# A fused decoder block on eight cores: order of the first sums and transposes, loads from two queues, value blocks moved forward, output in two column halves

## The chip, the cores and the metric

The kernel runs on the eight NeuronCores of one Trainium2 chip. Each core works on two of sixteen sequences, independently of the others. The metric is the device time of the slowest core in microseconds (us). A core has five engines that work side by side: TensorE (PE, matmuls and transposes; PEld is its loading of weights), VectorE (DVE), ScalarE (ACT), GpSimd (POOL) and SyncE (SP), which here only issues DMAs. They wait for one another through semaphores.

## The reference

Three sublayers follow one another, each added to the stream x (16 x 64 x 256, float32), each fed with a layer norm of x:

```
x = x + bitlinear(attention(bitlinear(LN(x), w_qkv)), w_proj)      # 16 heads of 16, causal
x = x + cross_attention(LN(x), ctx)                                # 16 heads of 128, RMS norm of q and k
x = x + base(LN(x)) + shared_low_rank(LN(x)) + routed_low_rank(LN(x))   # 6 experts, best 2
```

A bitlinear quantises its input row by row (round to 127 steps of the row's largest magnitude) and its weight to -1, 0, 1 by the mean magnitude of the whole weight:

```
s  = 127 / max|x| ;  xq = round(x*s)/s
sw = 1 / mean|w|  ;  wq = clip(round(w*sw), -1, 1)/sw
```

So no projection can start before all of w_qkv has been read and its magnitudes summed. In the last sublayer the output is y = c_rs * (gate-weighted low rank part) + y_own, where y_own = base part * norm factor + x + bias.

## The kernel before

Each core holds its two sequences as 128 rows (partitions) by 256 columns. Everything is issued by hand: one program per engine, and the order of the work on an engine is the order in which the program is written. Semaphores alone tie the engines together.

**Loads.** SP issues, in this order, the three pieces of the self attention's weights (w_raw 0, 1, 2 for q, k, v, L297), the context, Wk in two halves, w_proj, Wv in two halves, Wo, Wq and the weights of the last sublayer. ScalarE's queue issues x (L380), ahead of its table load.

**First sums.** `weight_magnitudes(i)` (L383) on ScalarE takes magnitudes of a piece and accumulates them in a column of `wsum`; of piece 2 it takes 256 of the 512 columns, VectorE the other 256 (L627), after it has quantised x (xq, L623). TensorE adds `wsum` over the partitions with a matmul against ones (L961). From the total VectorE makes the thresholds and the ternary weights (`below`, `ternary`). TensorE's `warm` (L844) is a matmul of zeros whose result nobody reads, a filler: 14 stand at the start, 6 between x's transposes (L955) and the sums' matmul, 8 behind it, 4 in the tail ahead of the gate's transpose.

**Cross attention.** Four blocks each of keys (c0 to c3), values (v0 to v3) and channel-wise keys (k0 to k3, L876), and eight value outputs (o0 to o7, `value_outputs`, L892: a pair of heads' values times Wo) are written into PSUM banks and read out by ScalarE (`read`) or VectorE (`late_read_out`). The list RING gives the order in which three banks are filled in turn; a fill waits until the third fill before it was read. The list LATE (o1 p0 o3 o4 o6) does this with two banks, and the first two of it wait for reads of the queries (`late_claim`, L262). GpSimd squares the keys (`keys_squared`, L351) and scales them (`keys_scaled`, L358); VectorE sums the squares (`key_squares`, L570). The heads are handled in two halves: `query_squares` and `query_rms` give the norm of the queries, `cross_largest` and `cross_shift` the shift b_shift (L750), `cross_numerators` (ScalarE, L431) the exponentials, `cross_probs` (VectorE, L756 to L758) the probabilities Pb, `probs_by_key` (TensorE, L936) their transposes p0 and p1, and `cross_output` (TensorE, L944) the product with the value outputs.

**Tail.** VectorE makes the gate (L819) and c_rs, GpSimd adds the bias to x (x2b, L375), TensorE transposes the gate (L1136), VectorE multiplies it with the low rank part (hwT, L826) and makes y_own (L829), TensorE multiplies hwT with low_sb (L1138), VectorE makes y (L835), and SP stores it in one DMA (L316).

## Time and profile before

| | |
|---|---|
| time, three runs | 66.9 us median (66.87 to 67.2) |
| the profiled execution | 66.99 us, of which the slowest core's span is 65.2 |
| spans of the cores | 64.1 to 65.2 us |
| busy share of the span | PE 85%, PEld 59%, DVE 57%, ACT 46%, POOL 21% |
| chain that ended last | PE 49%, DVE 26%, ACT 9%, DMA 7%, issue 4% |
| DMA | 8.38 MB, mean 129 GB/s, nearly all in the first 31 us |
| loads, us from issue to landing | w_raw 5.0 (median of three), x 4.3, Wk 9.1, w_proj 9.7 |

The span runs from the first to the last instruction on a core; the rest of the execution's time lies around it. No engine is busy all the time: TensorE's 85% hold the fillers, and the chain passes from one engine to another. So what a change is worth is read where it acts: which engine waits there, and which strand of work ends that wait.

### The profile page before, as it was taken

The page shows a single profiled execution, that of the slowest core. Times are in us where ns is not written, and L with a number is a line of the kernel's source. Part 1 is how long each engine was busy: PE and PEld are TensorE (multiplying, and loading weights), DVE is VectorE, ACT ScalarE, POOL GpSimd, SP SyncE. Part 2 cuts the span into 40 slices and gives each one's busy share as a digit, 9 for nine tenths or more (in the row PEclk, how much of TensorE's full clock was granted, in tenths as well). Part 3 has the DMA queues.
Part 4 walks back from the last instruction along what each step waited for, and adds up shares of the span by engine and source line. Part 5 has one row for each costly group of instructions (what it writes and reads, how often), then busy time and mean ns, then how long its engine had stood idle before and what let it go on. Part 6 is the DMA issues. An engine that isn't in the chain of part 4 may idle for free.

```text
span 65.2 us, 1502 instructions; the slowest of 8 cores (64.1 to 65.2 us)
## 1 busy us (share of the span) xinstructions
PE 55.5 (85%) x568; PEld 38.8 (59%) x568; DVE 37.0 (57%) x115; ACT 30.2 (46%) x91; POOL 13.4 (21%) x37
## 2 busy tenths in 40 slices
PE   2999299879989965989999999894899999989730
PEld 1333053647757954979999998590665566438210
DVE  4008909984968989740893474039925403487540
ACT  2503920350797263650369659994675063034100
POOL 6880000000046920089019100000000000000400
PEclk9999999999999999999999999999999999999997
DMA  0498978988998999982000000000000000000002
GB/s 0 89 346 230 252 163 334 412 239 244 344 342 279 324 342 347 322 325 88 15 0 5 10 0 0 0 0 0 0 0 10 0 0 0 0 0 0 0 0 80
DMA packets 3302, 8.38 MB, mean 129 GB/s; under 512 B 496, under 2 KB 1120, under 8 KB 3296
## 3 DMA queue, kind: packets, MB, share of 16 engines
q1 hardware_dynamic: 3152, 8.17, 39.4%
q10 hardware_dynamic: 144, 0.13, 0.6%
q8 instruction: 4, 0.07, 0.4%
q14 instruction: 2, 0.02, 0.1%
HBM read 8.17 MB, written 0.13 MB: 127 GB/s over the span
## 4 chain that ended last, share of the span: by engine, by line
PE 49%; DVE 26%; ACT 9%; DMA 7%; issue 4%; DVEq 0%; ACTq 0%
PE bank L903 9%; PE bank L892 8%; DMA x_sb<-x 7%; PE bank L944 6%; ACT Pb L431 5%; PE bank L867 4%; PE bank L844 3%; PE bank L876 2%; PE bank L1001 2%; ACT kgT L410 2%; DVE wpT L553 2%; DVE minus L538 2%; PE bank L936 2%; PE bank L912 2%; PE bank L922 2%
## 5 line engine op out<-in xcount | busy, mean ns | idle before, releaser
L844 PE MATMUL bank<-warm_in 128*128 128x512 bf16 x39 | 11.9, 458 | 1.2 <-DVE warm_in L590 1.2
L844 PEld LDWEIGHTS bank<-warm_in 128*128 128x128 bf16 x39 | 4.3, 116 | 6.8 <-issue 3.7
L903 PE MATMUL bank<-xc2T,Wq_sb 128*128 128x128 f32 x64 | 7.9, 277 | 0.2 <-issue 0.2
L892 PE MATMUL bank<-Wo_sb,vT 128*64 128x256 f32 x64 | 7.9, 384 | 0.0
L351 POOL TENSOR_TENSOR k_sq<-k_tok 128x512 f32<-128x512 f32 x4 | 4.7, 1188 | 14.5 <-ACT k_tok L404 14.5
L903 PEld LDWEIGHTS bank<-xc2T,Wq_sb 128*128 128x128 f32 x64 | 7.5, 192 | 0.4 <-issue 0.3
L431 ACT ACTIVATE Pb<-bank,b_shift,q_ss 128x64 f32<-128x64 f32 x16 | 6.3, 403 | 0.9 <-DVE b_shift L750 0.9
L375 POOL TENSOR_TENSOR x2b<-x,bias_sb 128x256 f32<-128x256 f32 x1 | 0.7, 725 | 24.6 <-DVE gate L819 24.6
L358 POOL TENSOR_TENSOR k_tok<-k_tok,k_ss 128x512 f32<-128x512 f32 x4 | 4.1, 1040 | 7.8 <-DVE k_ss L532 7.8
L892 PEld LDWEIGHTS bank<-Wo_sb,vT 128*64 128x64 f32 x64 | 4.2, 137 | 2.2 <-issue 0.5
L588 DVE COPY VWo<-bank 128x512 f32<-128x512 f32 x4 | 2.7, 686 | 3.6 <-PE bank L892 3.6
L855 PE MATMUL bank<-Wk_sb,ctxT_sb 128*128 128x256 f32 x16 | 4.5, 398 | 0.0
L412 ACT ACTIVATE VWo<-bank 128x512 f32<-128x512 f32 x4 | 2.4, 592 | 4.5 <-PE bank L892 4.5
L867 PE MATMUL bank<-ctxT_sb,Wv_sb 128*128 128x128 f32 x32 | 4.4, 277 | 0.0
L570 DVE TENSOR_REDUCE k_ss<-k_sq 128x4 f32<-128x512 f32 x4 | 2.7, 678 | 2.5 <-POOL k_sq L351 2.5
L726 DVE COPY qT<-bank 128x512 f32<-128x512 f32 x4 | 2.8, 688 | 2.4 <-PE bank L903 2.4
L867 PEld LDWEIGHTS bank<-ctxT_sb,Wv_sb 128*128 128x128 f32 x32 | 4.0, 191 | 0.1
L944 PE MATMUL bank<-VWo,PTb 128*64 128x256 f32 x32 | 3.8, 382 | 0.0
L404 ACT ACTIVATE k_tok<-bank 128x512 f32<-128x512 f32 x4 | 2.4, 591 | 1.9 <-PE bank L855 1.9
L431 ACT ACTIVATION_READ_ACCUMULATOR Pb<-bank,b_shift,q_ss 128x1 f32 x16 | 3.2, 203 | 0.0
L410 ACT ACTIVATE kgT<-bank,g 128x512 f32<-128x512 f32 x4 | 2.7, 680 | 0.9 <-PE bank L876 0.9
L944 PEld LDWEIGHTS bank<-VWo,PTb 128*64 128x64 f32 x32 | 2.2, 137 | 1.4 <-DVE VWo L588 0.4
(180 smaller groups left out, 94.7 us busy)
## 6 DMA issues: line engine op xcount, KB each, us to landing
Wo_sb<-Wo SPq DMA_DIRECT2D x4, 512.0 KB, 15.3
Wq_sb<-Wq SPq DMA_DIRECT2D x4, 512.0 KB, 15.5
Wk_sb<-Wk SPq DMA_DIRECT2D x2, 512.0 KB, 9.1
Wv_sb<-Wv SPq DMA_DIRECT2D x2, 512.0 KB, 11.9
w_raw<-w_selfT SPq DMA_DIRECT2D x3, 256.0 KB, 5.0
ffn_sb<-ffn_w SPq DMA_DIRECT2D x1, 374.0 KB, 16.6
wp_raw<-w_projT SPq DMA_DIRECT2D x1, 256.0 KB, 9.7
bias_sb<-ffn_bias SPq DMA_DIRECT2D x1, 131.0 KB, 16.8
```

Source lines behind the costliest of these rows:

```text
L351: pool.tensor_tensor(k_sq[:, chunk(j), :], k_tok[:, chunk(j), :], k_tok[:, chunk(j), :], ALU.mult).then_inc(k_sq_r, 1)
L358: pool.tensor_tensor(k_tok[:, chunk(j), :], k_tok[:, chunk(j), :], by_head(k_ss[:, 5, chunk(j)], CH, XD), ALU.mult).then_inc(k_scaled, 1)
L410: act.activation(flat(kgT[:, chunk(i), :]), src, ACT.Identity, scale=g[:]).then_inc(ring_read, 1)
L431: last = act.activation(Pb[:, h, :], pair[t][:, (h - t * HP) * SEQ:(h - t * HP + 1) * SEQ], ACT.Exp, bias=b_shift[:, h:h + 1], scale=q_ss[ ...
L570: dve.tensor_reduce(k_ss[:, 0, chunk(i)], k_sq[:, chunk(i), :], AX.X, ALU.add).then_inc(k_ss_r, 1)
L726: dve.tensor_copy(flat(qT[:, chunk(j), :]), at[j % 2][:]).then_inc(qT_r, 1)
L844: pe.matmul(to[:], warm_in[:, 0:P], warm_in[:], start=True, stop=True)
L855: last = pe.matmul(ring_bank(f"c{i}")[:, to], ctxT_sb[:], Wk_sb[:, i * CH * XD:(i + 1) * CH * XD][:, to], start=True, stop=True)
L867: last = pe.matmul(ring_bank(f"v{i}")[:, q * P:(q + 1) * P], Wv_sb[:, h * XD:(h + 1) * XD], ctxT_sb[:], start=True, stop=True)
L892: last = pe.matmul(dst[halves[q], b * DIM:(b + 1) * DIM], vT[:, 2 * hp + q, halves[b]], Wo_sb[:, 2 * hp + q, :], start=True, stop=True)
L903: last = pe.matmul(at[j % 2][:, q * P:(q + 1) * P], Wq_sb[:, j, k, q * XD:(q + 1) * XD], xc2T[:, k, :], start=k == 0, stop=k == KT - 1)
L944: last = pe.matmul(small[halves[b], 0:DIM], PTb[:, hp, halves[b]], VWo[:, hp, b, :], start=hp == 0, stop=hp == HP - 1)
```

## The change

1. **Loads.** x and w_raw 1 go from SP, w_raw 0 and 2 from ScalarE's queue.
2. **Sums.** ScalarE takes 160 columns of piece 2, VectorE 352. The sums' matmul stands ahead of x's transposes, with 17 fillers ahead of it and none between.
3. **TensorE.** values(1) ends before the transposes of oq, the later value blocks move up by one, value_outputs(0) stands ahead of the first queries; value_outputs 1 and 2 move up one place each. RING has o0 behind v3. late_claim of o1 waits for three reads of queries and not four.
4. **GpSimd.** keys_squared(3) comes ahead of keys_scaled(0).
5. **ScalarE.** v3 and o0 are read before keys_rms(1); o2 is read ahead of the second half's exponentials.
6. **VectorE.** o1 is read and cross_probs(0) done before query_rms(1), and cross_largest(1) and cross_shift(1) follow.
7. **Tail.** The four fillers ahead of the gate's transpose go. The last matmul, y and its store are made in two halves of 128 columns, the left stored by SP, the right from ScalarE's queue; SP waits for both.

```diff
-WARM_UP = 14
-WARM_SUMS = 6
+WARM_UP = 17
+ACT_SHARE = 160
-        RING = "c0 c1 c2 c3 v0 v1 v2 v3 k0 k1 k2 k3 o0 o2 o5 p1 o7".split()
+        RING = "c0 c1 c2 c3 v0 v1 v2 v3 o0 k0 k1 k2 k3 o2 o5 p1 o7".split()
-                pe.wait_ge(qT_r, CHUNKS)
+                pe.wait_ge(qT_r, CHUNKS - 1 + n)
...
-            for i in range(3):
-                sp.dma_start(w_raw[:, i], w_selfT[i]).then_inc(ld_self[i], 16)
+            sp.dma_start(x_sb[:], x).then_inc(ld_x, 16)
+            sp.dma_start(w_raw[:, 1], w_selfT[1]).then_inc(ld_self[1], 16)
...
-            sp.dma_start(out, y[:]).then_inc(stored, 16)
+            sp.dma_start(out[:, 0:P], y[:, 0:P]).then_inc(stored, 16)
             sp.wait_ge(stored, 16)
+            sp.wait_ge(stored_right, 16)
...
             keys_squared(2)
+            keys_squared(3)
             keys_scaled(0)
             keys_scaled(1)
-            keys_squared(3)
...
-            act.dma_start(x_sb[:], x).then_inc(ld_x, 16)
+            for i in (0, 2):
+                act.dma_start(w_raw[:, i], w_selfT[i]).then_inc(ld_self[i], 16)
...
-                n = DIM if i == 2 else KT * DIM
+                n = ACT_SHARE if i == 2 else KT * DIM
...
+            read("v3")
+            read("o0")
             keys_rms(1)
-            read("v3")
...
-            read("o0")
+            read("o2")
             cross_numerators(1, 0, 4)
-            read("o2")
...
+            act.wait_ge(y_r, 2)
+            act.dma_start(out[:, P:DIM], y[:, P:DIM]).then_inc(stored_right, 16)
...
-            dve.tensor_reduce(wsum[:, 3:4], w_raw[:, 2, 1, :], AX.X, ALU.add,
+            dve.tensor_reduce(wsum[:, 3:4], flat(w_raw[:, 2])[:, ACT_SHARE:KT * DIM], AX.X, ALU.add,
...
+            late_read_out("o1")
             query_mean_squares(1)
+            cross_probs(0)
             query_rms(1)
             cross_largest(1)
             cross_shift(1)
-            cross_probs(0)
-            late_read_out("o1")
...
-            dve.scalar_tensor_tensor(y[:], pair[0][:, 0:DIM], c_rs[:], y_own[:], ALU.mult, ALU.add).then_inc(y_r, 1)
+            for side in range(2):
+                cols = slice(side * P, (side + 1) * P)
+                dve.wait_ge(y_mm, side + 1)
+                dve.scalar_tensor_tensor(y[:, cols], pair[side][:, 0:P], c_rs[:], y_own[:, cols], ALU.mult,
+                                         ALU.add).then_inc(y_r, 1)
...
-            warm(4)
-            pe.matmul(pair[0][:, 0:DIM], hwT[:], low_sb[:], start=True, stop=True).then_inc(y_mm, 1)
+            for side in range(2):
+                pe.matmul(pair[side][:, 0:P], hwT[:], low_sb[:, side * P:(side + 1) * P], start=True,
+                          stop=True).then_inc(y_mm, 1)
```

TensorE at the start, before and then after. `warm_in` is the filler, `wsum,ones` the sums' matmul, `ident_b,xq` x's transposes, `xqT,wqkT` the first projection:

```order
L844 MATMUL bank<-warm_in 128x512 x14
L955 MATMUL bank<-ident_b,xq 128x128 x2
L844 MATMUL bank<-warm_in 128x512 x6
L961 MATMUL bank<-wsum,ones 128x4
L844 MATMUL bank<-warm_in 128x512 x8
L971 MATMUL bank<-xqT,wqkT 128x128 x8
```

```order
L851 MATMUL bank<-warm_in 128x512 x17
L962 MATMUL bank<-wsum,ones 128x4
L966 MATMUL bank<-ident_b,xq 128x128 x2
L851 MATMUL bank<-warm_in 128x512 x8
L977 MATMUL bank<-xqT,wqkT 128x128 x8
```

The sums' matmul has moved ahead of the transposes, and the six fillers between them are gone.

TensorE from the self attention's output to the first queries, before and then after. `ctxT_sb,Wv_sb` are value blocks (four matmuls each), `ident_b,oq` the transposes of oq, `ident,xc` those of xc2, `xc2T,Wq_sb` the queries, `Wo_sb,vT` a value output:

```order
L867 MATMUL bank<-ctxT_sb,Wv_sb 128x128 x4
L1057 MATMUL bank<-ident_b,oq 128x128 x2
L867 MATMUL bank<-ctxT_sb,Wv_sb 128x128 x2
L1063 MATMUL bank<-wpT,oqT 128x256 x2
L867 MATMUL bank<-ctxT_sb,Wv_sb 128x128 x6
L1073 MATMUL bank<-ident,xc 128x128 x2
L867 MATMUL bank<-ctxT_sb,Wv_sb 128x128 x2
L903 MATMUL bank<-xc2T,Wq_sb 128x128 x8
L867 MATMUL bank<-ctxT_sb,Wv_sb 128x128 x2
```

```order
L874 MATMUL bank<-ctxT_sb,Wv_sb 128x128 x8
L1064 MATMUL bank<-ident_b,oq 128x128 x2
L874 MATMUL bank<-ctxT_sb,Wv_sb 128x128 x2
L1070 MATMUL bank<-wpT,oqT 128x256 x2
L874 MATMUL bank<-ctxT_sb,Wv_sb 128x128 x6
L1080 MATMUL bank<-ident,xc 128x128 x2
L899 MATMUL bank<-Wo_sb,vT 64x256 x4
L910 MATMUL bank<-xc2T,Wq_sb 128x128 x8
```

Two value blocks and not one stand ahead of oq's transposes, and a value output stands where half a value block stood. Further on, behind the transposes of the first probabilities (`ident,Pb`), two value outputs stand and not three.

VectorE in the second half of the cross attention, before and then after. `qT` is a read of queries, `q_ss` the norm (mean squares, then the root in three steps), `b_mx` and `b_shift` maximum and shift, `b_rs` and `Pb` the probabilities, `VWo` and `PTb` reads of value outputs and of p0:

```order
L726 COPY qT<-bank 128x512
L730 TENSOR_SCALAR q_ss<-bank,b_eps 128x8
L528 SCALAR_TENSOR_TENSOR q_ss<-q_ss 128x8
L530 TENSOR_TENSOR q_ss<-q_ss 128x8
L532 SCALAR_TENSOR_TENSOR q_ss<-q_ss 128x8
L742 TENSOR_REDUCE b_mx<-bank 128x8
L750 SCALAR_TENSOR_TENSOR b_shift<-b_mx,q_ss 128x8
L756 RECIPROCAL b_rs<-b_tot 128x8
L758 TENSOR_TENSOR Pb<-Pb,b_rs 128x512
L588 COPY VWo<-bank 128x512
L588 COPY PTb<-bank 128x512
L588 COPY VWo<-bank 128x512
```

```order
L730 COPY qT<-bank 128x512
L592 COPY VWo<-bank 128x512
L734 TENSOR_SCALAR q_ss<-bank,b_eps 128x8
L760 RECIPROCAL b_rs<-b_tot 128x8
L762 TENSOR_TENSOR Pb<-Pb,b_rs 128x512
L532 SCALAR_TENSOR_TENSOR q_ss<-q_ss 128x8
L534 TENSOR_TENSOR q_ss<-q_ss 128x8
L536 SCALAR_TENSOR_TENSOR q_ss<-q_ss 128x8
L746 TENSOR_REDUCE b_mx<-bank 128x8
L754 SCALAR_TENSOR_TENSOR b_shift<-b_mx,q_ss 128x8
L592 COPY PTb<-bank 128x512
L592 COPY VWo<-bank 128x512
```

The first half's probabilities and the read of o1 have moved ahead of the second half's root, maximum and shift.

## Rows read from the trace of the kernel before

**Rows 1.** Spans of the cores: span, mean granted clock.

```profile
core 3: 65.2 us, clock 0.994
...
core 4: 65.0 us, clock 0.991
```

**Rows 2.** Timeline, core 3, first 10 us: start, duration, engine, line, operation, idle time before.

```profile
0.74 1.31 SPq L297 DMA_DIRECT2D w_raw<-w_selfT  x3
...
1.19 5.75 PE L844 MATMUL bank<-warm_in 128*128 128x512 bf16 x14 [1.19 <-DVE warm_in L590]
...
5.11 0.43 DVE L595 BATCH_NORM_STATS2 a_st<-x_sb 128x6 f32<-128x256 f32 x1 [3.44 <-DMA x_sb<-x]
...
7.86 0.41 DVE L627 TENSOR_REDUCE wsum<-w_raw 128x1 f32<-128x256 f32 x1
...
7.91 0.19 ACT L389 ACTIVATION_READ_ACCUMULATOR w_abs<-w_raw 128x1 f32 x1
...
9.28 0.41 PEld L961 LDWEIGHTS bank<-wsum,ones 128*128 128x128 f32 x2
```

**Rows 3.** Timeline, core 3, around the oq transposes and first queries.

```profile
23.04 0.60 ACT L404 ACTIVATE k_tok<-bank 128x512 f32<-128x512 f32 x1 [1.52 <-PE bank L855]
...
24.41 0.35 DVE L697 TENSOR_SCALAR o_up<-o_sb,o_sc 128x256 f32<-128x256 f32 x1
...
25.15 0.28 PE L1057 MATMUL bank<-ident_b,oq 128*128 128x128 bf16 x2 [1.26 <-DVE oq L699]
...
28.65 2.02 PE L903 MATMUL bank<-xc2T,Wq_sb 128*128 128x128 f32 x16 [0.17 <-issue]
...
31.11 0.69 DVE L570 TENSOR_REDUCE k_ss<-k_sq 128x4 f32<-128x512 f32 x1 [2.55 <-POOL k_sq L351]
```

**Rows 4.** Timeline, core 3, second half's root to the first probabilities.

```profile
43.63 0.17 DVE L528 SCALAR_TENSOR_TENSOR q_ss<-q_ss 128x8 f32<-128x8 f32 x1 [0.52 <-ACT q_ss L425]
...
43.66 1.04 PE L892 MATMUL bank<-Wo_sb,vT 128*64 128x256 f32 x8
...
44.84 0.17 DVE L750 SCALAR_TENSOR_TENSOR b_shift<-b_mx,q_ss 128x8 f32<-128x8 f32 x1
...
45.89 0.66 PE L936 MATMUL bank<-ident,Pb 128*128 128x128 f32 x4 [1.20 <-DVE Pb L758]
...
46.59 0.69 DVE L588 COPY PTb<-bank 128x512 f32<-128x512 f32 x1
```

**Rows 5.** Chain of waits, core 3: start, duration, engine, output, line, count.

```profile
41.69 1.55 ACT Pb L431 x8
...
45.15 0.70 DVE Pb L758
...
46.55 2.74 PE bank L892 x24
...
54.49 1.75 PE bank L944 x16
...
60.42 0.86 PE bank L844 x4
```

**Rows 6.** Timeline, core 3, tail.

```profile
60.65 0.72 POOL L375 TENSOR_TENSOR x2b<-x,bias_sb 128x256 f32<-128x256 f32 x1 [24.61 <-DVE gate L819]
...
62.59 0.48 DVE L835 SCALAR_TENSOR_TENSOR y<-bank,c_rs,y_own 128x256 f32<-128x256 f32 x1 [0.40 <-PE bank L1138]
...
63.10 0.35 SPq L316 DMA_DIRECT2D out<-y  x1
```

**Rows 7.** Timeline, core 4, third weight piece and the sums' weight load.

```profile
7.73 0.42 ACT L389 ACTIVATE w_abs<-w_raw 128x256 bf16<-128x256 f32 x1 [0.23 <-DMA w_raw<-w_selfT]
...
9.09 0.41 PEld L961 LDWEIGHTS bank<-wsum,ones 128*128 128x128 f32 x2
```

**Rows 8.** Groups by line and shape, VectorE: count, busy us, mean ns, idle before.

```profile
L553 DVE SCALAR_TENSOR_TENSOR wpT<-wp_raw,above_at,minus 128x512 bf16<-128x512 f32 x1 | 1.3, 1340 | 0.1
...
L553 DVE SCALAR_TENSOR_TENSOR wvT<-w_raw,above_at,minus 128x512 bf16<-128x512 f32 x1 | 0.7, 740 | 0.0
```

More of the change, by code:

```diff
@@ L205, in decoder_block @@
         ld_wq = [sem(f"ld_wq{i}") for i in range(CHUNKS)]
-        stored = sem("stored")
+        stored, stored_right = sems("stored stored_right")
         warm_r, wzero_r = sems("warm_r wzero_r")
@@ L951, in _ @@
             warm(WARM_UP)
+            pe.wait_ge(ones_r, 1)
+            pe.wait_ge(wsum_r, 3)
+            pe.wait_ge(wsum_half_r, 1)
+            pe.matmul(small[:, 0:4], ones[:], wsum[:, 0:4], start=True, stop=True).then_inc(wtot_mm, 1)
             pe.wait_ge(ident_b_r, 1)
@@ L956, in _ @@
             last.then_inc(xq_tp, 1)
-            warm(WARM_SUMS)
-            pe.wait_ge(ones_r, 1)
-            pe.wait_ge(wsum_r, 3)
-            pe.wait_ge(wsum_half_r, 1)
-            pe.matmul(small[:, 0:4], ones[:], wsum[:, 0:4], start=True, stop=True).then_inc(wtot_mm, 1)
             warm(WARM_TERNARY, pair[0])
@@ L1052, in _ @@
             values(0)
+            values(1)
             pe.wait_ge(oq_r, 1)
@@ L1058, in _ @@
             last.then_inc(oq_tp, 1)
-            values(1, (0,))
+            values(2, (0,))
             pe.wait_ge(oqT_r, 1)
@@ L1064, in _ @@
             last.then_inc(proj_mm, 1)
-            values(1, (1,))
-            values(2)
+            values(2, (1,))
+            values(3)
             pe.wait_ge(low_r, 2)
@@ L1074, in _ @@
             last.then_inc(xc2_tp, 1)
-            values(3, (0,))
+            value_outputs(0)
             pe.wait_ge(x1_r, 1)
@@ L1078, in _ @@
             queries(0)
-            values(3, (1,))
             keys_by_channel(0)
@@ L1088, in _ @@
             keys_by_channel(3)
-            value_outputs(0)
+            value_outputs(1)
             query_squares(1)
             cross_scores(1)
-            value_outputs(1)
+            value_outputs(2)
             probs_by_key(0)
-            value_outputs(2)
             value_outputs(3)
```

5 lines of the change are left out of this document (2 added, 3 removed).

## The prediction, made before the changed kernel had run

> **What bounds the kernel now.** I read the spans by core first, then the chain of waits in order of time, then the timeline around every place where that chain passes through a part that the change touches. The slowest core is core 3 with 65.2 us, core 4 follows with 65.0 [rows 1]. The profiled execution took 66.99 us, so 1.79 us lie outside the span; the median of the three runs shown, 66.9, is 0.09 less. All sums below are made against 66.99.
>
> At the start two strands meet in the weight sums. x lands, VectorE normalises and quantises it from 5.11 us and then sums half of the third weight piece from 7.86 to 8.27; ScalarE ends its own sums at 8.10 [rows 2]. The sums' matmul could therefore start near 8.3, yet its weight load starts at 9.28 [rows 2], because x's transposes and six fillers stand ahead of it. Everything on VectorE up to the scores hangs on that matmul.
>
> In the middle VectorE is the bound until the oq transposes: TensorE stands idle 1.26 us ahead of 25.15 [rows 3]. From 28.65 TensorE has work in a row up to the third chunk of the keys, then ScalarE leads (key reads and exponentials), then VectorE: its chain from the second half's reciprocal root at 43.63 to the shift at 44.84, and only then the first half's probabilities at 45.15. TensorE waits 1.20 us for these at 45.89 [rows 4]. From there on it works almost without a gap to the end of the cross attention at 56.24, so a microsecond taken from TensorE there is a microsecond of the end [rows 5].
>
> In the tail four fillers take 0.86 us on the chain at 60.42 [rows 5], while VectorE's gate was made before GpSimd, which waits for it, starts at 60.65 [rows 6].
>
> **The start.** Fillers 14 to 17, the other 6 go, the sums' matmul comes first. VectorE's share grows from 256 to 352 columns: 0.41 us in proportion is 0.57, so it ends at 7.86 + 0.57 = 8.43 and not 8.27; ScalarE's share falls from 256 to 160 columns and ends before 8.10. With 0.05 us of signalling the weight load starts at 8.48, against 9.28: a gain of 0.8 on core 3. Do 17 fillers block it? Fourteen took 5.75 us from 1.19 [rows 2], 0.41 each, so 17 would end at 8.2; at the 0.43 us of a filler at the slow pace it is 8.5. They just fit, and cost 0.05 at most. x's transposes now follow the sums; their result is wanted only by the first projection, for which VectorE must first turn the sums into thresholds and ternary weights (three operations of half a microsecond and more), so they are covered. If the eight fillers behind them delay that projection by 0.1, VectorE does not feel it, since it hangs on the second one.
>
> The loads: SP issued three weight pieces in 1.31 us [rows 2]. Now x and piece 1 go from SP, pieces 0 and 2 from ScalarE's queue, so piece 2 is issued 0.43 earlier and SP reaches everything behind it 0.43 earlier. x still runs beside piece 0, so I leave its landing where it was. The loss is piece 1: it is now beside piece 2 and can land as late. On core 3 there is slack. On core 4, piece 2 landed only at 7.73 and the weight load started at 9.09 [rows 7]; if both pieces land at 7.73 there, ScalarE needs one whole piece and the short one, some 0.6 + 0.5, the load starts at 8.9, and the gain is only 0.2. Core 4 (65.0 - 0.2) would then be the slowest and the gain of the kernel 0.4. Between 0.4 and 0.8 I take 0.7, nearer to core 3's rows, which is the slowest and waited for x.
>
> The Trainium skill (DMA: Bandwidth & Descriptors, "Issuing engines are not separate DMA queues") says that DMAs of several engines share the same 16 DMA engines and that issuing from two only saves issue time. By that rule nothing but the 0.43 us of issue is won; with or without it my sum is the same, because I count no bandwidth.
>
> **TensorE's order from 22 to 30 us.** One whole block of values moves ahead of the oq transposes, where TensorE idles 1.26 us [rows 3]; the block costs about 0.9 and fits. The last block of values thus ends before the transposes of xc2, and the first value output (0.91, from 2.74 for three [rows 5]) takes the place of its two halves (0.9 together) around the first queries. The queries start 0.45 later than at 28.65 and the key transposes behind them at the same time as before: gain nothing here, but one value output is already paid. Value outputs 1 and 2 each move up one place, and behind the first half's probabilities only two stand and not three: 2.74/3 = 0.91 us less ahead of the cross output.
>
> GpSimd squares the fourth key chunk before it scales the first two. VectorE waited for that chunk until 31.11 [rows 3] and read the first queries only after it; it will read them near 31.1. TensorE has the same work in the same order up to ScalarE's exponentials, so this gain is not on the chain; if it were, it would be up to 1 us. The cost lies elsewhere: the chunk is there at 23.64 (the read at 23.04 for 0.60), and GpSimd's 1.04 us now fall on VectorE's oq chain, over the scaling at 24.41 [rows 3]. That such work can collide is shown by wpT's instruction, 1.34 us beside GpSimd's squares against 0.74 for the same operation and size alone [rows 8]. So the cost is between 0 (most operations beside GpSimd show their usual time) and 0.6, the whole of that difference; I take 0.2, nearer to the end that most rows show.
>
> The Trainium skill (SBUF — State Buffer, "Who interferes with whom") says that GpSimd and VectorE share a port pair as an exclusive lock, taken by VectorE operations with two inputs in SBUF and by tensor_scalar in its fast modes. The trace agrees for the first kind: wpT has two inputs in SBUF and took 1.34 us and not 0.74. By that rule the scaling at 24.41 would stand until GpSimd ends near 24.7, 0.3 us, and by the rows alone perhaps nothing.
>
> **VectorE's order from 41 to 50 us.** The first half's probabilities (reciprocal and product, an estimated 0.2 + 0.70 [rows 5]) come ahead of the second half's root, as soon as ScalarE's eighth exponential ends at 43.24 [rows 5]. They are done near 44.15, and not 45.85. Step by step for TensorE: value output 2 runs 43.66 to 44.70 [rows 4] (it was number 1), the probabilities' transposes follow at 44.70 instead of 45.89, gain 1.19; with the 0.91 from above 2.10 us ahead of the first cross output. The price: root, maximum and shift, from 43.63 to 45.01, move 0.5 later to 45.5. Who waits? ScalarE's second exponentials, 1.55 us for four [rows 5]: 45.5 + 3.1 = 48.7, which is no later than before, since ScalarE's read of o2 is no longer in their midst, where it waited until TensorE had filled that bank behind 46.55; now o2 is full at 44.70. VectorE's read of PTb (0.69 [rows 4]) starts at 45.5, ends at 46.25, and value output 4 that needs its bank begins at 46.3: it just fits. Its read of o3 ends at 47.0, before the cross output at 47.2. The second probabilities are ready at 49.65, their transposes stand behind three value outputs and a cross output, near 50.0, and do not wait. I take 2.05 for the stretch. If the delay of 0.5 were on the chain, the stretch would give 1.5; if every one of these fits failed, 1.0, which is the gain of ScalarE's strand alone.
>
> **The tail.** Without the four fillers TensorE transposes the gate at 60.55 and not at 60.42 + 0.86 = 61.28. But y_own needs GpSimd's x2b, 60.65 + 0.72 = 61.37 [rows 6], which nothing shortens: y_own starts at 61.4 and ends 0.48 later (y's duration, the same size [rows 6]) at 61.88. The two half matmuls are done by then (61.1 + 0.7). y's halves, 128 columns each: between 0.24 (half of 0.48) and 0.48; I take 0.33, so the right half ends at 62.53, before 62.59 + 0.48 = 63.07. That is 0.55. The store: 63.10 to the end of the span at 65.2 are 2.1 us [rows 6]. The left half goes 0.3 earlier from SP, the right one from ScalarE's queue. Half the bytes could save up to 0.2, the second queue could cost 0.1; I take 0.05. Tail: 0.6, between 0.2 and 0.9.
>
> The Trainium skill (DMA: Bandwidth & Descriptors, "Rules for kernel authors") speaks against cutting a transfer in two: the parts share the engines and gain nothing. By it the tail would be 0.55, from VectorE and the fillers only; if the whole of y had stayed in one store it would be about 0.45.
>
> **Sum.** 0.7 + 2.05 - 0.2 + 0.6 = 3.15; 66.99 - 3.15 = 63.84, so 63.8 us, 4.7% less.
>
> **Rivals.**
> - *The middle gives half.* VectorE's strand (shift 0.5 later, then reads of PTb and o3) or ScalarE's reads hold TensorE; the stretch gives 1.0: 64.9 us. For it: value output 4 has 0.05 us to spare. Against it: each later step has some tenths. Chance 0.17.
> - *The start gives nothing*, because piece 1 lands behind piece 2's share of the queues or x lands later beside it; 66.99 - 2.45 = 64.5. For it: core 4's wait for the third piece [rows 7]. Against it: core 3 has the larger span and x as its strand. Chance 0.13.
> - *More than counted.* Both ends of the start and the tail, no collision on GpSimd, a first query read that helps: 0.8 + 2.1 + 0.9 = 3.8, 63.2 us. Chance 0.10.
> - *Slower than before.* TensorE drops to the lower of its two clock levels because the 10 fillers are gone. Place: from the sums' matmul to the first queries, 9.3 to 28.65. TensorE has 49% of the chain by the page, 9 us of these 19; at half the clock they take 9 more, 63.8 + 9 = 72.8 us. It decides once 3.2 us are added, a third of that stretch. For it: fillers at 0.41 us in the first microseconds show what the low level costs. Against it: the granted clock is 0.99 or more over the span [rows 1], and TensorE stood idle from 6.94 (1.19 + 5.75) until xq was made, and now it is idle less. Chance 0.03.
> - *The change does nothing measurable*, as the strands of other engines take over all of it (66.9). Chance 0.02.
>
> Forecast 63.8 with 0.55, its own range 63.4 to 64.3. The range that holds 8 in 10 reaches to the first two rivals: 63.1 to 65.2. Faster than before by over 0.5% (about what a measurement of this kernel can tell from no change): 0.95; within it 0.02; slower 0.03.
>
> **What would show it.** The sums' weight load at 8.3 to 8.6 on the slowest core; no idle time over 0.4 us ahead of the oq transposes; the first queries about 0.4 later and the keys' transposes level once the start's gain is taken off; the probabilities' transposes directly behind a value output; the exponentials of the second half in one row of eight; y_own released by GpSimd's x2b. I am wrong if a wait for PTb's or o3's read stands ahead of a value or cross output, if the cores' first weight sums are ended by a DMA, or if the stores take over 2.2 us.

## The result, and the profile after

| | before | after |
|---|---|---|
| time, median | 67.05 us (66.87 to 67.38, four runs) | 63.69 us (63.46 to 63.82, four runs) |
| profiled execution / span of its slowest core | 66.99 / 65.2 | 63.78 / 62.0 |
| busy share, PE / DVE / ACT / POOL | 85 / 57 / 46 / 21% | 86 / 62 / 49 / 22% |
| chain that ended last | PE 49, DVE 26, ACT 9, DMA 7, issue 4% | PE 49, DVE 21, DMA 10, ACT 9, issue 4% |

The ratio is 0.949, with a 95% interval of 0.944 to 0.954. The time was forecast as 63.8. Executions in which a single core ran some 2 us longer at a mean granted clock of 0.97 (seven of the 32 of the kernel before that ran beside the experiments, none of the ten of the changed kernel) are left out of the ratios, and two experiments have no ratio because too few of theirs were comparable.

The profile of after, spans by core (span, mean granted clock); it answers [rows 1]:

```profile
core 1: 61.2 us, clock 1.000
...
core 6: 62.0 us, clock 1.000
```

Every core is 2.1 to 3.6 us shorter than before, 3.0 in the median, and 1.78 us lie outside the span, as before (1.79). So the gain is inside the cores, and it can be cut into stretches between events that every core passes. The first row ends where VectorE reads the weight sums (before L632, after L636), the last row is the tail from the start of x2b. The six stretches between are equal on all eight cores to 0.02 us, so one core stands for all. The last row ends with the landing of the store and differs between cores (4.51 to 4.62 before, 4.13 to 4.29 after):

| from, to | before, core 3 | after, core 6 | gained | forecast |
|---|---|---|---|---|
| start to sums read | 9.82 | 9.18 | 0.64 | 0.7 |
| to oq's transposes | 15.33 | 15.46 | -0.13 | -0.2 |
| to first queries | 3.50 | 3.84 | -0.34 | -0.45 |
| to third read of the channel-wise keys | 9.61 | 9.13 | 0.48 | 0.45 |
| to transposes of the first probabilities | 7.63 | 6.37 | 1.26 | 1.19 |
| to x with the cross attention added | 10.38 | 9.51 | 0.87 | 0.91, less 0.05 |
| to GpSimd's x2b | 4.38 | 4.38 | 0 | 0 |
| to the end of the span | 4.55 | 4.13 | 0.42 | 0.6 |

The sum is 3.20, and 65.2 - 62.0 is 3.2.

**The start.** The chain of waits of after, core 6 (start, duration, engine, output, line, count):

```profile
1.17 6.46 DMA w_raw<-w_selfT
...
7.64 1.05 ACT w_abs L391 x4
```

The chain up to 7.6 us is now a DMA: piece 1 of the weights, issued by SP behind x. In the kernel before the chain ran over x and VectorE [rows 2]. The timeline of after, core 6, tells it from both sides (start, duration, engine, line, operation, idle time before and its releaser):

```profile
1.19 5.86 PE L851 MATMUL bank<-warm_in 128*128 128x512 bf16 x17 [1.19 <-DVE warm_in L594]
...
4.87 0.43 DVE L599 BATCH_NORM_STATS2 a_st<-x_sb 128x6 f32<-128x256 f32 x1 [3.20 <-DMA x_sb<-x]
...
7.64 0.63 ACT L391 ACTIVATE w_abs<-w_raw 128x512 bf16<-128x512 f32 x1 [0.80 <-DMA w_raw<-w_selfT]
7.83 0.52 DVE L631 TENSOR_REDUCE wsum<-w_raw 128x1 f32<-128x352 f32 x1
...
8.75 0.30 PEld L962 LDWEIGHTS bank<-wsum,ones 128*128 128x128 f32 x2 [2.20 <-issue]
8.78 0.36 PE L962 MATMUL bank<-wsum,ones 128*128 128x4 f32 x2 [1.74 <-ACT w_abs L391]
...
9.18 0.16 DVE L636 TENSOR_REDUCE wtot<-bank 128x1 f32<-128x4 f32 x1 [0.82 <-PE bank L962]
```

VectorE's share ends at 8.35, ScalarE's at 8.69, because ScalarE stood 0.80 us until piece 1 had landed. The seventeen fillers are over by 7.05 and block nothing.

The same, core 1 of after, whose strand is x:

```profile
4.55 0.43 DVE L599 BATCH_NORM_STATS2 a_st<-x_sb 128x6 f32<-128x256 f32 x1 [2.88 <-DMA x_sb<-x]
...
8.36 0.16 DVE L636 TENSOR_REDUCE wtot<-bank 128x1 f32<-128x4 f32 x1 [0.54 <-PE bank L962]
```

From x's first step to the sums' read are 3.81 us here, against 4.71 on core 3 before (5.11 in [rows 2] to 9.82) and 4.70 or 4.71 on the other seven. So a core whose strand is x gains 0.90 behind x, and core 6 with 4.31 got 0.40 of it; the other 0.50 went into the wait for piece 1. All eight cores of this profile show such a wait on ScalarE, of 0.18 to 1.43 us.

**Around oq.** The timeline of after, core 6, for [rows 3]:

```profile
23.07 1.04 POOL L352 TENSOR_TENSOR k_sq<-k_tok 128x512 f32<-128x512 f32 x1 [0.50 <-ACT k_tok L406]
...
23.77 0.48 DVE L701 TENSOR_SCALAR o_up<-o_sb,o_sc 128x256 f32<-128x256 f32 x1
...
24.64 0.29 PE L1064 MATMUL bank<-ident_b,oq 128*128 128x128 bf16 x2 [0.50 <-DVE oq L703]
...
30.63 0.69 DVE L730 COPY qT<-bank 128x512 f32<-128x512 f32 x1 [0.30 <-PE bank L910]
```

TensorE's idle time ahead of oq's transposes is 0.50 and not 1.26: the moved value block lies in it. GpSimd's squares now run beside the scaling o_up, up to its last 0.14 us (23.07 + 1.04 = 24.11, and o_up ends at 24.25); it takes 0.48 and not 0.35. The first queries are read as soon as they are there, 0.30 behind VectorE's work, where VectorE waited 2.55 us for GpSimd.

**The probabilities.** The timeline of after, core 6, for [rows 4]:

```profile
43.98 0.66 PE L943 MATMUL bank<-ident,Pb 128*128 128x128 f32 x4
...
44.75 0.68 DVE L592 COPY PTb<-bank 128x512 f32<-128x512 f32 x1
44.87 0.40 ACT L433 ACTIVATE Pb<-bank,b_shift,q_ss 128x64 f32<-128x64 f32 x1 [0.17 <-DVE b_shift L754]
...
46.44 1.49 PEld L951 LDWEIGHTS bank<-VWo,PTb 128*64 128x64 f32 x16 [0.23 <-DVE VWo L592]
46.46 1.93 PE L951 MATMUL bank<-VWo,PTb 128*64 128x256 f32 x16
...
49.18 0.66 PE L943 MATMUL bank<-ident,Pb 128*128 128x128 f32 x4
```

TensorE transposes the first probabilities without an idle time (1.20 before), then makes two value outputs and goes on with the cross output. The weight load of that waits 0.23 for the read of o3, the matmul itself does not. ScalarE's second row of exponentials starts at once behind the shift and is not broken by a read.

**The tail.** The timeline of after, core 6, for [rows 6]:

```profile
57.87 0.72 POOL L376 TENSOR_TENSOR x2b<-x,bias_sb 128x256 f32<-128x256 f32 x1 [23.95 <-DVE gate L823]
...
58.27 0.29 DVE L830 TENSOR_TENSOR hwT<-bank,hT 112x128 f32<-112x128 f32 x1 [0.28 <-PE bank L1140]
...
58.71 0.48 DVE L833 SCALAR_TENSOR_TENSOR y_own<-bank,c_nw,x2b 128x256 f32<-128x256 f32 x1
59.29 0.61 DVE L841 SCALAR_TENSOR_TENSOR y<-bank,c_rs,y_own 128x128 f32<-128x128 f32 x2
59.67 0.35 SPq L316 DMA_DIRECT2D out<-y  x1
59.94 0.35 ACTq L525 DMA_DIRECT2D out<-y  x1
```

From x2b's start to hwT are 0.40 us, against 0.85 before (60.65 in [rows 6] to 61.50). y_own starts 0.12 behind x2b's end (58.59), as forecast in kind. y ends at 59.90, 2.03 behind x2b's start, where it ended 2.42 behind it.

### The profile page after: what moved, and what is told of

Same layout as the page of the kernel before. It is cut to its first block, busy times and chain, and to the rows that moved or that the text cites. A ratio compares the mean times of both kernels' runs of the same rounds, so it can differ in the third digit from the quotient of the medians.

```text
span 62.0 us, 1494 instructions; the slowest of 8 cores (61.2 to 62.0 us)
## 1 busy us (share of the span) xinstructions
PE 53.6 (86%) x562; PEld 38.0 (61%) x563; DVE 38.3 (62%) x116; ACT 30.5 (49%) x91; POOL 13.5 (22%) x37
## 4 chain that ended last, share of the span: by engine, by line
PE 49%; DVE 21%; DMA 10%; ACT 9%; issue 4%; POOLq 1%; DVEq 1%; SPq 1%; ACTq 0%
PE bank L899 11%; DMA w_raw<-w_selfT 10%; PE bank L910 9%; PE bank L951 6%; PE bank L919 3%; PE bank L929 3%; PE bank L874 3%; ACT Pb L433 3%; PE bank L883 2%; PE bank L1007 2%; ACT kgT L412 2%; DVE wpT L557 2%; DVE minus L542 2%; PE bank L943 2%; ACT w_abs L391 2%
## 5 line engine op out<-in xcount | busy, mean ns | idle before, releaser
L851 PE MATMUL bank<-warm_in 128*128 128x512 bf16 x31 | 9.4, 457 | 1.4 <-DVE warm_in L594 1.2
L851 PEld LDWEIGHTS bank<-warm_in 128*128 128x128 bf16 x32 | 3.4, 114 | 5.9 <-issue 3.1
L420 ACT ACTIVATE q_sq<-qT 128x512 f32<-128x512 f32 x4 | 2.5, 627 | 3.2 <-DVE qT L730 3.2
```

Source lines behind the costliest of these rows:

```text
L851: pe.matmul(to[:], warm_in[:, 0:P], warm_in[:], start=True, stop=True)
```

## The experiments

My theory was the forecast's: start, middle and tail add up, each by what its own wait or work gave. Three kernels do one part each; four undo one detail of the changed kernel, one of them in two runs; three ask further.

**The start alone.** Loads, sums and fillers of the changed kernel in the kernel before:

```diff
-WARM_UP = 14
-WARM_SUMS = 6
+WARM_UP = 17
+ACT_SHARE = 160
-            for i in range(3):
-                sp.dma_start(w_raw[:, i], w_selfT[i]).then_inc(ld_self[i], 16)
+            sp.dma_start(x_sb[:], x).then_inc(ld_x, 16)
+            sp.dma_start(w_raw[:, 1], w_selfT[1]).then_inc(ld_self[1], 16)
```

> The kernel before with the start alone: loads from two queues, 160/352 columns, sums' matmul ahead of x's transposes behind 17 fillers. My theory (the parts add up; the slowest cores' thresholds came 0.64 us earlier in the changed kernel, 9.82 to 9.18): 66.3 to 66.5 us, ratio 0.990 to 0.994 on 67.0. Rival (the start's gain exists only with the value blocks moved forward, since TensorE's idle time ahead of oq would take it): no change. Second rival (the second load queue alone makes the first sums late on some core): ratio 1.00 or above.

Measured: 66.45 us (66.37 to 66.48 in three executions), ratio 0.990, interval 0.986 to 0.994. That is 0.4 to 0.9 us off by the interval, and the start's 0.64 lies in it. A fourth execution took 133.22 us, with six cores at 105 to 131 us; it is the one that was profiled, so the stretches of this kernel cannot be read, and why it took so long is open.

**The middle alone.** RING, the orders of TensorE, ScalarE, VectorE and GpSimd from oq on; start and tail as before:

```diff
-        RING = "c0 c1 c2 c3 v0 v1 v2 v3 k0 k1 k2 k3 o0 o2 o5 p1 o7".split()
+        RING = "c0 c1 c2 c3 v0 v1 v2 v3 o0 k0 k1 k2 k3 o2 o5 p1 o7".split()
...
+            late_read_out("o1")
             query_mean_squares(1)
+            cross_probs(0)
             query_rms(1)
```

> The kernel before with the middle alone: orders of TensorE, VectorE, ScalarE and GpSimd, RING and late_claim. My theory: the stretch from the oq transposes to the last cross output is 2.27 us shorter, less 0.13 on the oq chain: 2.1 us, so 64.9 us, ratio 0.968. Rival (the middle gains only because the start shifted it against the loads): under 1 us, ratio over 0.985.

Measured: 65.39 to 67.36 us, median 66.37, without a ratio, and no execution reached the 64.9 that was expected. The stretches from the sums' read to x are those of the changed kernel on every core (15.48, 3.83, 9.14, 6.36, 9.52, together 2.12 us less than before), so the middle did what it should, and six cores of the profile end at 62.2 to 62.8. Cores 1 and 7 end at 64.7 and 65.6, both at a mean granted clock of 0.974. Core 7's timeline at the start:

```profile
1.59 4.89 PE L845 MATMUL bank<-warm_in 128*128 128x512 bf16 x13
...
6.02 0.43 DVE L596 BATCH_NORM_STATS2 a_st<-x_sb 128x6 f32<-128x256 f32 x1 [4.34 <-DMA x_sb<-x]
...
9.01 0.37 PE L956 MATMUL bank<-ident_b,xq 128*128 128x128 bf16 x2 [2.53 <-DVE xq L624]
...
9.17 2.77 PE L845 MATMUL bank<-warm_in 128*128 128x512 bf16 x6
...
12.20 0.16 DVE L633 TENSOR_REDUCE wtot<-bank 128x1 f32<-128x4 f32 x1 [3.01 <-PE bank L962]
```

Its clock by stretch (us; busy and number of instructions of PE, PEld, DVE, ACT, POOL; granted clock; DMA share; GB/s):

```profile
9.00:10.00 1.00, 0.99 (x4) 0.48 (x5) 0.19 (x1) 0.41 (x2) 0.00 (x0) 0.50 0.96 176
10.00:12.00 2.00, 2.00 (x7) 1.06 (x6) 0.00 (x0) 0.00 (x0) 0.00 (x0) 0.50 0.99 211
```

x landed late here (6.02), TensorE stood idle for 2.53 us, and its granted clock fell to 0.50, its lower level of 1.2 GHz. The six fillers between x's transposes and the sums' matmul then took 2.77 us, and their weight loads stood 0.43 us apart; at the higher level the six take 1.46. VectorE had its share ready at 9.19 and read the sums at 12.20: it stood 3.01 us. From x's first step to the sums' read are 6.18 us here and 6.12 on core 1, against 4.71 on the other six cores.

The timeline of core 1 shows that a late x is not all of it:

```profile
8.15 0.32 PE L956 MATMUL bank<-ident_b,xq 128*128 128x128 bf16 x2 [1.98 <-DVE xq L624]
```

Its x came at 5.16, and its fourteen fillers were over at 6.17. Core 6 of the kernel with the tail alone has its x at 5.16 too; its fillers ran to 6.83, it was idle 1.31 us, and its clock stayed at 1.00. So in the old order a late x can be paid twice, in its own lateness and in slow fillers behind it, if TensorE loses its clock in the wait. The changed kernel has no filler between the sums and their matmul: on core 7 of the run with the order of the probabilities undone, below, x came at 5.74, its clock stayed at 1.00, and the sums were read 3.80 behind it.

**The tail alone.** Four fillers out, last matmul, y and store in halves:

```diff
-            warm(4)
-            pe.matmul(pair[0][:, 0:DIM], hwT[:], low_sb[:], start=True, stop=True).then_inc(y_mm, 1)
+            for side in range(2):
+                pe.matmul(pair[side][:, 0:P], hwT[:], low_sb[:, side * P:(side + 1) * P], start=True,
+                          stop=True).then_inc(y_mm, 1)
```

> The kernel before with the tail alone: no four fillers ahead of the gate's transpose, last matmul, y and store in two halves from two queues. My theory: 0.43 us less (gate to y 2.56 to 2.17, store 2.10 to 2.06): 66.6 us, ratio 0.993. Rival (TensorE's clock or its restart costs what the fillers took): no change or slower.

Measured: 66.66 us (66.51 to 66.70), ratio 0.993, interval 0.990 to 0.996: 0.3 to 0.6 us. The steps of its tail are those of the changed kernel: 0.40 from x2b's start to hwT, 0.43 to y_own, 0.59 to y, 0.38 to the issue of the store.

The parts add up as far as they can be told: 0.67 (0.010 of 67) for the start, 2.12 for the middle by its stretches, 0.47 (0.007 of 67) for the tail make 3.3, and the whole gave 0.051 of 67, 3.4. The middle's term is read from its profile and not from its time.

**The order of the probabilities undone.** In the changed kernel, VectorE's old order:

```diff
-            late_read_out("o1")
             query_mean_squares(1)
-            cross_probs(0)
             query_rms(1)
             cross_largest(1)
             cross_shift(1)
+            cross_probs(0)
+            late_read_out("o1")
```

> The changed kernel with VectorE's order of before in the second half (root, maximum and shift of the second half ahead of the first half's probabilities and of the read of o1). My theory: TensorE waits 1.2 us again ahead of the first probabilities' transposes, so 1.2 us of the middle's 2.1 go back: 64.9 us, ratio 0.967; the 0.9 of the value output that was paid earlier stay. Rival (ScalarE's unbroken eight exponentials, which then start 0.5 us earlier, are what counts): under 0.5 us slower than the changed kernel, ratio under 0.957.

Measured: 65.12 us (64.93 to 65.54), ratio 0.974, interval 0.969 to 0.979. The stretch to the first probabilities' transposes is 7.63 again and the next 9.61: 1.27 + 0.09 = 1.36 us, nearly all of the loss against the changed kernel (65.12 to 63.69). That is more than the 1.2 expected. The rival, under 0.5 us, falls. The timeline of this kernel, core 7, shows the old wait back:

```profile
44.87 0.69 DVE L762 TENSOR_TENSOR Pb<-Pb,b_rs 128x512 f32<-128x512 f32 x1
...
45.62 0.66 PE L943 MATMUL bank<-ident,Pb 128*128 128x128 f32 x4 [1.21 <-DVE Pb L762]
```

The idle time ahead of the transposes, 1.21 us, is that of [rows 4]. So the biggest single term of the change is this reordering of two short VectorE strands, with the read of o1 that moved along with them, and the value output that had moved ahead of the queries gives 0.77 of its 0.87 without it (10.38 to 9.61).

**GpSimd's order undone.**

```diff
-            keys_squared(3)
             keys_scaled(0)
             keys_scaled(1)
+            keys_squared(3)
```

> The changed kernel with GpSimd's order of before (fourth squares behind the scaling of the first two key chunks). My theory: the oq chain loses its collision (scaling of o 0.48 us in the changed kernel, 0.35 before), 0.13 us faster, unless the first query read, which waits for these squares again (32.8 and not 30.6 us), sets back TensorE's third queries: that read must then be done before them, and TensorE would wait up to 0.3 us. Together 0.1 faster to 0.3 slower than the changed kernel: ratio 0.948 to 0.954. Rival (the order is worth most of a microsecond): ratio over 0.96.

Measured: 63.79 us (63.57 to 64.00), ratio 0.953, interval 0.950 to 0.957, no difference from the changed kernel. The timeline of its slowest core says why it is none:

```profile
23.62 0.35 DVE L701 TENSOR_SCALAR o_up<-o_sb,o_sc 128x256 f32<-128x256 f32 x1
...
30.31 0.69 DVE L574 TENSOR_REDUCE k_ss<-k_sq 128x4 f32<-128x512 f32 x1 [2.55 <-POOL k_sq L352]
```

and its chain of waits:

```profile
32.90 1.93 PE bank L910 x16
```

o_up is back at 0.35 and oq's transposes come 0.13 earlier. But VectorE waits 2.55 us for the squares again, and the third block of queries takes TensorE 1.93 us of the chain where the changed kernel's takes 1.79. The stretch from oq's transposes to the third key read is 13.11, against 12.97. What the collision costs, the earlier read of the queries gives back, 0.14 us each.

**The four tail fillers kept.**

```diff
+            warm(4)
             pe.wait_ge(gate_sum_r, 1)
```

> The changed kernel with the four fillers ahead of the gate's transpose put back. My theory: the gate's transpose starts near 58.5 instead of 57.88 (0.6 us), of which GpSimd's bias addition and y_own hide 0.3: 0.2 to 0.4 us slower than the changed kernel, ratio 0.952 to 0.955. Rival (what bounds the tail is GpSimd's bias addition and y_own, all of it): no change. Rival 2 (the fillers hold the clock): faster.

Measured: 64.18 us (64.01 to 64.25), ratio 0.959, interval 0.954 to 0.963. That is 0.5 us more than the changed kernel's 63.69, and 0.4 more than the two kernels beside it on the same chip that differ by nothing measurable from the changed one (63.79 with GpSimd's order undone, 63.78 with x2b made early). Expected were 0.2 to 0.4 us and a ratio up to 0.955, so the loss is at or above the upper end. The timeline of its slowest core (5):

```profile
57.31 1.02 PE L851 MATMUL bank<-warm_in 128*128 128x512 bf16 x4
...
57.70 0.72 POOL L376 TENSOR_TENSOR x2b<-x,bias_sb 128x256 f32<-128x256 f32 x1 [23.96 <-DVE gate L823]
...
58.55 0.29 DVE L830 TENSOR_TENSOR hwT<-bank,hT 112x128 f32<-112x128 f32 x1 [0.72 <-PE bank L1141]
58.76 0.48 DVE L833 SCALAR_TENSOR_TENSOR y_own<-bank,c_nw,x2b 128x256 f32<-128x256 f32 x1
...
59.53 0.61 DVE L841 SCALAR_TENSOR_TENSOR y<-bank,c_rs,y_own 128x128 f32<-128x128 f32 x2 [0.30 <-PE bank L1144]
```

hwT starts 0.85 behind x2b's start and y 1.83 behind it, where the changed kernel has 0.40 and 1.42. So the fillers alone are worth 0.41 us. From x2b's start to y's end are 2.44 us on every core here, 2.41 on every core of before and 2.03 on every core of after: with the fillers kept, the two halves of y gain nothing. The whole of the tail's gain up to y is the four fillers.

**x2b made early.** GpSimd waits for xc3 and not for the gate:

```diff
-            pool.wait_ge(gate_r, 1)
+            pool.wait_ge(xc3_r, 1)
```

> The changed kernel, GpSimd adding the bias as soon as xc3 is made (about 54.5 us) and not behind the gate. In the changed kernel y_own waits for it until 58.71, while hwT is done at 58.56. My theory: y_own starts at 58.58 and y's first half at 59.1: 0.1 to 0.15 us faster, ratio 0.947. Rival (y's first half is held by its matmul, which ends at 59.1 or later, so nothing): same. Rival 2 (the addition now collides with VectorE's steps behind xc3): 0.2 to 0.5 us slower.

Measured: 63.78 us (63.38 to 64.18), ratio 0.952, interval 0.948 to 0.957: nothing. The timeline of its core 1:

```profile
58.49 0.47 DVE L833 SCALAR_TENSOR_TENSOR y_own<-bank,c_nw,x2b 128x256 f32<-128x256 f32 x1
...
59.26 0.61 DVE L841 SCALAR_TENSOR_TENSOR y<-bank,c_rs,y_own 128x128 f32<-128x128 f32 x2 [0.30 <-PE bank L1143]
```

y_own now follows hwT directly (0.21 and not 0.44), but y's first half then waits for its matmul, 0.77 behind y_own and not 0.58. From hwT to y are 0.98 us against 1.02: the two waits are nearly equal, and the matmul's comes only 0.04 before that of GpSimd. The 0.1 to 0.15 us expected did not come; the rival held.

**One load queue.** The loads of before in the changed kernel, run twice:

```diff
+            for i in range(3):
+                sp.dma_start(w_raw[:, i], w_selfT[i]).then_inc(ld_self[i], 16)
...
+            act.dma_start(x_sb[:], x).then_inc(ld_x, 16)
```

> The changed kernel with the loads issued as before (x from ScalarE's queue, the three weight pieces from SP). In the changed kernel ScalarE waits on all eight cores for piece 1 (0.18 to 1.43 us). My theory: piece 1 is late because it shares the DMA engines with piece 2 from the other queue; with the old loads that wait goes, and the sums' weight load on the slowest core starts at 8.3 to 8.6 instead of 8.75: 63.4 to 63.7 us, ratio to the kernel before 0.946 to 0.950. Rival (two queues bring the third piece earlier and that is what the start lives from): 0.3 us or more slower than the changed kernel, ratio 0.954 or more.

Measured: 64.53 us (64.36 to 64.57), where 63.4 to 63.7 was expected, on a chip that gave the kernel before 67.22, and without a ratio. Its profile had two cores on which the stretch from the first queries to the third key read was 10.12 and 10.04 us at mean clocks of 0.98 and 0.97, and 9.14 on the others. So it does not speak on the loads, and I ran it again beside the changed kernel on one chip:

> The changed kernel itself, as the yardstick of the next three on one chip: 63.4 to 63.9 us, ratio 0.949 on the kernel before (0.944 to 0.954).

> The changed kernel with the loads issued as before, beside the changed kernel on one chip. In the profiles so far the median landing of x, read from VectorE's first step, is 4.09 us over the 40 cores of five profiles with two queues and 4.54 over the 32 cores of four with the old loads, while piece 1 is late only with two queues. My theory: the two cancel, the thresholds come as early (8.6 us in the median of both), and the time is the same within 0.3 us: ratio 0.946 to 0.956. Rival 1 (x's earlier landing wins): 0.3 to 0.5 us slower than the changed kernel. Rival 2 (piece 1's wait wins): 0.2 or more faster.

Measured: the changed kernel 63.62 us (63.52 to 63.87, six runs), ratio 0.949, interval 0.946 to 0.952; with the loads of before 63.38 (63.19 to 63.67, six runs), ratio 0.945, interval 0.942 to 0.948. The intervals overlap. The two queues bring nothing, and perhaps cost 0.2 us. In the profiles the sums are read at 8.67 us with two queues and 8.71 with one (medians of the cores), at 8.89 and 8.99 on the last core. The two parts of the reason are each in the traces. x lands earlier with two queues: VectorE's first step on it has its median at 4.09 us over 40 cores of five profiles (after and the four experiments just ahead of this one), against 4.54 over 32 cores of four profiles with the loads of before; the two profiles of this pair have 4.17 and 4.73. And ScalarE waits for piece 1 on all cores of after and on five of eight of its repetition, with one queue (this run's profile) on none; there it waits for piece 2, on four cores, 0.19 to 0.71 us.

The Trainium skill (DMA: Bandwidth & Descriptors, "Issuing engines are not separate DMA queues") says that a second issuing engine saves no more than the time of issuing. The times agree: 63.62 with two queues and 63.38 with one. What the second queue did change is which transfer lands first, x by 0.45 us and piece 1 the other way.

**Another order of the pieces.** x, piece 1 and piece 2 from SP, piece 0 from ScalarE's queue, and x2b early:

```diff
-            sp.dma_start(w_raw[:, 1], w_selfT[1]).then_inc(ld_self[1], 16)
+            for i in (1, 2):
+                sp.dma_start(w_raw[:, i], w_selfT[i]).then_inc(ld_self[i], 16)
...
-            for i in (0, 2):
+            for i in (0,):
```

> The changed kernel with piece 0 alone from ScalarE's queue and x, piece 1 and piece 2 in a row from SP, and GpSimd's bias addition right behind xc3 (which alone gained 0.04 us in its profile). My theory (piece 1 is late because piece 2 runs beside it): piece 1 lands before ScalarE wants it on most cores, x stays early, and the thresholds come 3.8 us after x or 1.1 after piece 2: 8.3 us in the median instead of 8.6, time 0.1 to 0.4 us less than the changed kernel, ratio 0.943 to 0.947. Rival (the bytes of all three pieces are the bound, whatever their order): the same time.

Measured: 63.43 us (63.15 to 63.99, six runs), ratio 0.946, interval 0.942 to 0.950. In its profile the sums are read at 8.06 to 8.54 us, median 8.30, the earliest of all, and the cores end at 60.8 to 61.4. The timeline of core 5, its slowest:

```profile
7.49 0.34 ACT L392 ACTIVATE w_abs<-w_raw 128x160 bf16<-128x160 f32 x1 [0.28 <-DMA w_raw<-w_selfT]
...
8.54 0.16 DVE L637 TENSOR_REDUCE wtot<-bank 128x1 f32<-128x4 f32 x1 [0.54 <-PE bank L963]
```

Piece 1 is there when ScalarE wants it on seven of the eight cores; on six it waits for piece 2, 0.21 to 1.01 us. By the profile the sums are read some 0.4 us earlier, by the times 0.2 us are won, within the intervals. So neither this kernel nor the one with one queue is shown to beat the changed kernel; both have the lower median.

**Eight fillers at the start and not seventeen.**

```diff
-WARM_UP = 17
+WARM_UP = 8
```

> The changed kernel with 8 fillers at the start and not 17. In one profile with 14 fillers a core whose x landed at 6.0 us stood idle on TensorE from 6.5 to 8.97, the granted clock fell to 0.50 until 12.3, and the thresholds came 3 us after the sums were ready. With 8 fillers TensorE is idle from about 4.6 us to 8.2 on every core. My theory: the clock falls to the lower level on every core, the matmuls between 8 and 12 us and the scores behind them take twice as long: 1.5 to 3 us slower than the changed kernel, ratio 0.97 to 0.99. Rival (the fillers only fill time, the clock stays or comes back at once): within 0.3 us of the changed kernel.

Measured: 66.03 us (65.53 to 66.14), ratio 0.980, interval 0.974 to 0.985, 2.4 us slower than the changed kernel on the same chip. Core 7, its slowest, reads its sums at 9.18 like core 6 of after, so the two can be laid side by side. Its clock by stretch (columns as above):

```profile
8.00:9.00 1.00, 0.42 (x3) 0.45 (x3) 0.44 (x1) 0.35 (x2) 0.00 (x0) 0.57 1.01 217
...
10.00:12.00 2.00, 2.00 (x6) 0.76 (x5) 1.83 (x7) 0.00 (x0) 0.00 (x0) 0.50 1.04 322
```

and its timeline:

```profile
8.58 0.56 PE L962 MATMUL bank<-wsum,ones 128*128 128x4 f32 x2 [3.79 <-DVE wsum L631]
...
9.17 3.62 PE L851 MATMUL bank<-warm_in 128*128 128x512 bf16 x8
...
15.43 0.69 DVE L657 TENSOR_TENSOR kTa<-bank,a_row 128x512 f32<-128x512 f32 x1 [2.60 <-PE bank L977]
```

The same first step behind the projections in after, core 6:

```profile
9.11 1.89 PE L851 MATMUL bank<-warm_in 128*128 128x512 bf16 x8
...
13.09 0.69 DVE L657 TENSOR_TENSOR kTa<-bank,a_row 128x512 f32<-128x512 f32 x1 [0.26 <-PE bank L977]
```

TensorE stood idle 3.79 us ahead of the sums' matmul, and its granted clock was 0.50 from 9 us to 15. The eight fillers took 3.62 us and not 1.89, the projections ended later, and kTa came at 15.43 and not 13.09: 2.34 us. From the sums' read to oq's transposes are 17.81 us here, against 15.46, a loss of 2.35; this execution, 66.14, is 2.36 slower than that of after. Elsewhere the stretches are equal. On the other cores the stretch is 16.37 to 17.12, and with seventeen fillers it is 15.46 to 15.48 on every core of after. So the fillers are no ornament: without nine of them TensorE falls to half pace behind the wait for the loads, for a time and on every core.

## Why the prediction was right or wrong, point by point

- **Total.** 63.84 was forecast against 63.78 for the profiled execution: 3.15 against 3.20. The start and the tail came out smaller, by 0.06 and 0.18, the middle with GpSimd's term larger, by 0.29, and this cancels. That the total is met to 0.06 us is in part luck.
- **Middle: mechanism right, size near.** 2.05 less 0.2 for GpSimd was forecast, 2.14 measured (46.45 to 44.31 from the sums' read to x, with GpSimd's part in it). Moved to before's time scale by the 0.64 of the start, the transposes of the first probabilities came at 44.62 (forecast 44.70), the read of PTb at 45.39 (45.5), the read of o3 ended at 47.02 (47.0), the cross output began at 47.10 (47.2) and the second transposes at 49.82 (50.0). The rival that gave this stretch half falls, since no matmul waits for PTb or o3. It was near: the weight load of the cross output waited 0.23 for o3's read, and by the letter of the forecast such a wait was to be a sign of being wrong. Another sign failed: idle time of at most 0.4 us was forecast ahead of oq's transposes, and 0.50 is there.
- **GpSimd's collision: real, but its term did not reach the sum.** I had taken 0.2; 0.13 was lost on the oq chain. What failed is the step "this gain is not on the chain": the earlier read of the queries gave back 0.14 (the run with GpSimd's order undone), so both cancel. The Trainium skill (SBUF — State Buffer, "Who interferes with whom") would have let the scaling stand until GpSimd had ended. The trace disagrees with a full wait: it started at 23.77 and ended at 24.25, while GpSimd worked until 24.11, and behind a full wait its usual 0.35 would have ended near 24.46, an estimate. It took 0.48 us, as long as y and y_own of the same size.
- **Start: size near, steps wrong.** 0.7 was forecast, 0.64 came. The sums' weight load was forecast at 8.3 to 8.6 on the slowest core and stands at 8.75. "I leave its landing where it was" failed: x lands 0.45 us earlier. "On core 3 there is slack" also failed as a statement on the slowest core: piece 1 ended the weight sums there, which I had named as a sign of being wrong, and it took back 0.50 of the 0.90 that the new order gave behind x. The first error hides the second. So the rival "the start gives nothing" had its mechanism right and its size wrong. The forecast's 0.8 for a core bound by x measured 0.90, and that this comes from the order of TensorE and the shares and not from the second queue is shown by the run with one load queue: 3.80 or 3.81 from x to the sums' read on four of its cores, as with two queues. The order and the shares were not tried apart. The seventeen fillers were forecast to end at 8.2 or 8.5 and just fit; they ended at 7.05, since those from 5.4 us on took little over half the time.
- **Tail: over-sized by 0.18.** y_own was released by x2b, as said. Of the 0.55 for y, 0.39 came. y_own started 0.12 behind x2b's end where I had allowed 0.03, and y's first half stood 0.10 behind y_own, for which I had nothing; the halves took 0.61 together, 0.05 less than I had allowed. The store: 2.13 us from y's end to the span's end before (63.07 to 65.2), 2.10 after (59.90 to 62.0), but over all cores 2.10 to 2.21 before and 2.10 to 2.26 after, so the 0.05 is not shown. The step that failed is the gain from the halves: the gain is the four fillers (0.41 when they were put back).
- **The slower case did not come, but its mechanism exists.** TensorE kept its clock here. The forecast's "now it is idle less" did not hold on the slowest core: 1.74 us ahead of its first real matmul, against 1.15 before. With nine fillers fewer at the start it lost it, at a price of 2.4 us. I had priced it at 9 us, half the clock over the whole stretch; it lasted from about 8.5 to 15 us on the slowest core.

## What to carry to other kernels

Where an engine with much work ends the kernel, look for the short strand that feeds it and stands behind something nobody waits for yet: putting 0.9 us of VectorE's work ahead of another 1.4 us was worth 1.36 us of the whole kernel. Put work that needs nothing (a value block, a value output) into the idle time ahead of a wait, and take it out of the row behind. Fillers are measured by taking them away: without nine of those at the start the kernel is 2.4 us slower here, without four others in the tail 0.4 faster.

## What the runs showed that I had not expected

- How long TensorE stands idle does not by itself tell whether it loses its clock. With the middle alone it was idle 1.98 us (core 1) and 2.53 us (core 7), and the granted clock was 0.50 afterwards. With eight fillers it was idle 3.13 to 3.79 us, and on all eight cores the next eight fillers took 2.99 to 3.62 us, where they take 1.89 in after. Yet core 6 of after kept 1.00 across 1.74 us, core 4 of the first run with one load queue across 2.34, and core 7 of the run with the order of the probabilities undone across 2.24, each with 1.89 for the next eight. What decides is open. The last of these in its timeline:

```profile
9.15 0.35 PE L962 MATMUL bank<-wsum,ones 128*128 128x4 f32 x2 [2.24 <-DVE wsum L631]
```

- The granted clock does not tell the pace in the first microseconds. The fillers of after, core 6, start at 1.19 and stand 0.43 us apart to about 5.4 and under 0.25 from there on, with a granted clock of 1.00 in the row for 5 to 7 us and of nine tenths or more in every slice of the page. On core 1 with eight fillers the row reads 1.00 throughout, while its second eight fillers took 3.62 us. How long they take is the better witness.
- A VectorE scaling of 128x256 takes 0.35 us alone and 0.48 beside a GpSimd multiplication that covers all but its last 0.14.
- Splitting the store of 128 KB over two queues changed the time from y's end to the span's end by 0.03 us on the slowest cores, and not beyond the spread of the others.
- Why the one-queue kernel showed two cores with a longer stretch and a clock of 0.97 to 0.98 in one run and none in the other stays open. On one of them, core 3, the granted clock is 0.81 from 32 to 37 us.
